# DLRM tower on one core: a twelfth one-hot table for two of the four tiles, 58 gathers, and a new step order

### Which function is being tuned?

```python
e = jnp.stack([tbl_0[ids[:, 0]], tbl_1[ids[:, 1]], ..., tbl_25[ids[:, 25]]], axis=1)
combined = jnp.concatenate([dense[:, None, :], e], axis=1)            # 512 x 27 x 128
interactions = jnp.einsum('bfd,bgd->bfg', combined, combined)
iu, ju = jnp.triu_indices(27, k=1)
z = interactions[:, iu, ju].reshape(512, -1)                           # 351 pairs
h = jnp.concatenate([z, dense], axis=1)
h = jnp.maximum(h @ W_top1 + b_top1, 0.0)                              # 479 -> 512
h = jnp.maximum(h @ W_top2 + b_top2, 0.0)                              # 512 -> 256
y = h @ W_top3
```

### What does the change do?

A twelfth table (1250 rows) is read by one-hot matmuls for tiles 2 and 3 alone; it has a `back` and no `front`. Tiles 0 and 1 still gather 15 vectors each, tiles 2 and 3 gather 14: 58 gathers. Everything that is made for this table has half width (`samples(j)`, also in the id spread and the id copy, whose edits are left out below). ScalarE copies the ids of a table one step earlier. The steps have a new order: the first line has six groups and then the front of table 9; the backs of table 11 stand between and behind the grams of tile 0; one `mlpz` more lies behind the last gram. SyncE issues both stores of a tile before its first load, with a semaphore for each half. Layer 2 uses the other half of its bank, and its last VectorE step waits for the one before.

```diff
--- before.py
+++ after.py
@@ -35,13 +35,13 @@
 ROWS = [1000, 1000, 12500, 125000, 1000, 1250, 12500, 1000, 12500, 12500, 1250, 12500, 1000, 1250,
         1250, 1000, 1000, 12500, 12500, 1250, 1250, 12500, 1250, 1000, 1000, 1250]
 N_FULL = 11
-N_LATE = 0
+N_LATE = 1
 N_ONEHOT = N_FULL + N_LATE
 SPLIT = N_FULL - 2
 ONEHOT = sorted(range(len(ROWS)), key=lambda f: ROWS[f])[:N_ONEHOT]
 GATHERED = ONEHOT[N_FULL:] + [f for f in range(len(ROWS)) if f not in ONEHOT]
 ORDER = [0] + [1 + f for f in ONEHOT[:N_FULL] + GATHERED]
-SIZES = [(4, 4, 4, 3), (4, 4, 4, 3), (4, 4, 4, 2, 1), (4, 4, 4, 2, 1)]
+SIZES = [(4, 4, 4, 3), (4, 4, 4, 3), (4, 4, 3, 2, 1), (4, 4, 3, 2, 1)]
 
 
 def group(t, g):
@@ -62,15 +62,12 @@
 
 
 SCHEDULE = """
-    onehot onehot onehot group onehot group onehot group onehot group onehot onehot group onehot
-    group front back group front
-    back group gram gram gram back gram gram gram back gram gram
-    gram gram gram gram group mlpd gram gram gram gram group group
-    mlpz mlpz mlpz mlpz group group mlp2 mlp2 mlp2 mlp2 mlpd
-    gram gram gram mlpz gram gram mlpz gram mlpz gram gram mlpz group group mlp2 mlp2 mlp2 mlp2 group mlpd
-    group group mlpz gram gram gram mlpz gram gram gram gram gram
-    mlpz mlpz mlp2 mlp2 mlp2 mlp2 mlpd
-    mlpz mlpz mlpz mlpz mlp2 mlp2 mlp2 mlp2
+    onehot onehot onehot group onehot group onehot group onehot group onehot onehot group onehot group front
+    back back front group group gram gram gram back back gram gram gram gram gram gram back group group
+    group back mlpd group gram gram gram gram gram gram group mlpz mlpz mlpz gram gram gram gram mlpz group
+    mlp2 mlpd mlp2 gram gram gram group mlp2 mlpz mlp2 mlpz gram gram group mlpz group mlpz mlp2 group mlp2
+    mlp2 gram gram gram gram mlp2 mlpd mlpz gram gram gram gram mlpz mlpz mlpz mlp2 mlp2 mlp2 mlpd mlp2 mlpz
+    mlpz mlpz mlpz mlp2 mlp2 mlp2 mlp2
 """
 OHB = 4
 
@@ -185,7 +182,7 @@
         s_ones = sem("s_ones")
         s_gram = sem("s_gram")
         s_near, s_z = sem("s_near"), sem("s_z")
-        s_store = [sem(f"s_store{i}") for i in range(2)]
+        s_store = [[sem(f"s_store{i}_{half}") for half in range(HALVES)] for i in range(2)]
         s_zt = [sem(f"s_zt{i}") for i in range(2)]
         s_h1m, s_h1 = sem("s_h1m"), sem("s_h1")
         s_h1d = sem("s_h1d")
@@ -223,6 +220,17 @@
 
         def ktiles(j):
             return ROWS[ONEHOT[j]] // TR
+
+        def samples(j):
+
+            return BACK if j >= N_FULL else slice(0, TILES * P)
+
+        def reuse(engine, j):
+
+            if j >= N_FULL:
+                engine.wait_ge(s_back, j - 2 - SPLIT + 1)
+            elif j >= 2:
+                engine.wait_ge(s_ohused, 2 * (j - 1))
 
         def half_rows(j, half):
             return half * (ktiles(j) // 2), (half + 1) * (ktiles(j) // 2)
@@ -293,16 +301,25 @@
             sp.dma_start(b2_sb[:], b2.to_broadcast([P, H2])).then_inc(s_w2, 16)
             sp.dma_start(w3_sb[:], w3.to_broadcast([P, H2])).then_inc(s_w2, 16)
             sp.wait_ge(s_ones, 1)
+
+            def store(t, half):
+
+                sp.wait_ge(s_z, HALVES * t + half + 1)
+                sp.dma_start(z_dram[t, half], z[:, t % 2, half]).then_inc(s_store[t % 2][half], 16)
+
+            def load(t, half):
+
+                sp.wait_ge(s_store[t % 2][half], 16 * (t // 2 + 1))
+                if t >= 2 and half == 0:
+                    sp.wait_ge(s_h1m, 2 * (t - 1))
+                sp.dma_start(zt[0:ZP, t % 2, half].rearrange("p q c g -> p q (c g)"), pair_rows(t, half)
+                             ).then_inc(s_zt[t % 2], 16)
+
             for t in range(TILES):
-                for half in range(HALVES):
-                    sp.wait_ge(s_z, HALVES * t + half + 1)
-
-                    sp.dma_start(z_dram[t, half], z[:, t % 2, half]).then_inc(s_store[t % 2], 16)
-                    sp.wait_ge(s_store[t % 2], 32 * (t // 2) + 16 * (half + 1))
-                    if t >= 2 and half == 0:
-                        sp.wait_ge(s_h1m, 2 * (t - 1))
-                    sp.dma_start(zt[0:ZP, t % 2, half].rearrange("p q c g -> p q (c g)"), pair_rows(t, half)
-                                 ).then_inc(s_zt[t % 2], 16)
+                store(t, 0)
+                store(t, 1)
+                load(t, 0)
+                load(t, 1)
             sp.wait_ge(s_y, TILES)
             sp.dma_start(out.rearrange("(p t) o -> p (t o)", t=TILES), y_sb[:]).then_inc(s_out, 16)
             sp.wait_ge(s_out, 16)
...
@@ -494,19 +511,17 @@
                 act.wait_ge(s_near_ids, j + 1)
                 if j >= 2:
                     act.wait_ge(s_oha, j - 1)
-                nc.scalar.activation(distance[:, j % 2, :], ids_near[:, j % TB, :], ACT.Abs,
+                nc.scalar.activation(distance[:, j % 2, samples(j)], ids_near[:, j % TB, samples(j)], ACT.Abs,
                                      bias=const_sb[0:TR, C_NEG + k - 1:C_NEG + k]).then_inc(s_dist, 1)
-                if 2 * j >= OHB:
-                    act.wait_ge(s_ohused, 2 * (j + 1) - OHB)
+                reuse(act, j)
                 act.wait_ge(s_dist, j + 1)
-                nc.scalar.activation(onehot[:, (2 * j + 1) % OHB, k // 2 - 1, :], distance[:, j % 2, :], ACT.Relu,
+                nc.scalar.activation(onehot[:, (2 * j + 1) % OHB, k // 2 - 1, samples(j)], distance[:, j % 2, samples(j)], ACT.Relu,
                                      bias=1.0, scale=-1.0).then_inc(s_oha, 1)
 
             def part_hi(j):
 
                 act.wait_ge(*loaded(j))
-                if j >= 2:
-                    act.wait_ge(s_ohused, 2 * (j - 1))
+                reuse(act, j)
                 nc.scalar.activation(table_hi[:, j % 2, 0:ktiles(j), :], table[:, j % TB, 0:ktiles(j), :],
                                      ACT.Copy).then_inc(s_hi, 1)
 
@@ -521,17 +536,22 @@
             act.wait_ge(s_const, 16)
             share(0)
             first_hi(1)
+            ids_down(1)
             n = 0
             for s in steps:
-                if s[0] in ("onehot", "front") and s[1] + 1 < N_ONEHOT:
-                    ids_down(s[1] + 1)
+                if s[0] in ("onehot", "front") and s[1] + 1 < N_FULL:
                     part_hi(s[1] + 1)
                     share(s[1] + 1)
+                if s[0] in ("onehot", "front") and s[1] + 2 < N_ONEHOT:
+                    ids_down(s[1] + 2)
                 if s in moves or s[0] == "back" and s[2] == 1:
                     n = moved(s)
                     if n not in by_dve:
                         act.wait_ge(*filled(n))
                         nc.scalar.activation(column_out(n), column_in(n), ACT.Copy).then_inc(s_act, 1)
+                    if s[0] == "back" and s[2] == 1 and N_FULL <= s[1] + 2 < N_ONEHOT:
+                        part_hi(s[1] + 2)
+                        share(s[1] + 2)
                 elif s[0] == "mlpz" and s[2] == 1:
                     t = s[1]
                     act.wait_ge(s_h1m, 2 * t + 1)
@@ -545,7 +565,7 @@
                         act.wait_ge(s_w2, 48)
                     if t >= 2:
                         act.wait_ge(s_y, t - 1)
-                    nc.scalar.activation(h2_ps[t % 2][:, 0:H2], b2_sb[:], ACT.Copy).then_inc(s_h2b, 1)
+                    nc.scalar.activation(h2_ps[t % 2][:, BACK], b2_sb[:], ACT.Copy).then_inc(s_h2b, 1)
 
         @block.vector
         def _(dve):
@@ -566,8 +586,7 @@
                 else:
                     dve.wait_ge(s_first[half], 32)
                 dve.wait_ge(*high_part(j, half))
-                if j >= 2:
-                    dve.wait_ge(s_ohused, 2 * (j - 1))
+                reuse(dve, j)
                 nc.vector.tensor_tensor(table_lo[:, j % 2, a:b, :], table[:, j % TB, a:b, :],
                                         table_hi[:, j % 2, a:b, :].bitcast(f32), ALU.subtract).then_inc(s_lo, 1)
 
@@ -577,12 +596,14 @@
                 dve.wait_ge(s_near_ids, j + 1)
                 for half in range(2):
                     h = 2 * j + half
-                    if h >= OHB:
+                    if j >= N_FULL:
+                        reuse(dve, j)
+                    elif h >= OHB:
                         dve.wait_ge(s_ohused, h - OHB + 1)
                     for c in range(k // 2 - 1 if half else k // 2):
                         row = half * (k // 2) + c
                         last = nc.vector.tensor_scalar(
-                            onehot[:, h % OHB, c, :], ids_near[:, j % TB, :], float(row), None, ALU.is_equal)
+                            onehot[:, h % OHB, c, samples(j)], ids_near[:, j % TB, samples(j)], float(row), None, ALU.is_equal)
                         if j == 0:
                             last.then_inc(s_oh0, 1)
                     if j:
@@ -592,17 +613,19 @@
             prepare(0)
             n = 0
             for s in steps:
-                if s[0] in ("onehot", "front") and s[1] + 1 < N_ONEHOT:
+                if s[0] in ("onehot", "front") and s[1] + 1 < N_FULL:
                     prepare(s[1] + 1)
```

(14 more changed lines are left out.)

### What did one profiled run look like?

The page is one execution under the profiler, slowest core; times in us unless marked ns, Lnnn a source line. Parts: engine busy times, 40 slices in busy tenths (PEclk is TensorE's granted clock), DMA queues, the critical chain, the costliest instruction groups (busy, mean ns, idle before and its releaser), DMA issues.

```text
span 105.0 us, 3480 instructions
## 1 busy us (share of the span) xinstructions
PE 97.8 (93%) x1487; PEld 82.3 (78%) x1487; DVE 56.0 (53%) x139; ACT 49.9 (48%) x86; POOL 63.8 (61%) x65
## 2 busy tenths in 40 slices
PE   4999989999999999999999989599999999899891
PEld 1347858888888788899899978599998998799790
DVE  5699969998988997999402033031120410343011
ACT  3595779999898897997130103043001332200010
POOL 5677777887777777877777777777777600000000
PEclk9999999999999999999999999999999999999999
DMA  2899998774673869995112325335423430013100
GB/s 51 234 255 279 250 242 197 233 206 100 218 229 86 267 169 261 276 288 189 50 50 56 96 65 139 94 105 131 93 56 94 117 82 0 6 50 89 29 0 1
DMA packets 10946, 14.26 MB, mean 136 GB/s; under 512 B 6018, under 2 KB 7938, under 8 KB 10932
## 3 DMA queue, kind: packets, MB, share of 16 engines
q1 hardware_dynamic: 8844, 10.01, 34.9%
q0 software_dynamic: 1920, 3.94, 14.5%
q10 hardware_dynamic: 168, 0.11, 0.7%
HBM read 13.13 MB, written 0.92 MB: 134 GB/s over the span
## 4 chain that ended last, share of the span: by engine, by line
PE 67%; DMA 15%; DVE 5%; SPq 4%; issue 4%; ACT 2%; ACTq 0%; DVEq 0%
PE h_ps L349 16%; PE gram L423 16%; PE ring L349 14%; PE h_ps L452 10%; DMA table<-tbl 8%; DMA zt<-z_dram 4%; DMA z_dram<-z 4%; PE h_ps L466 3%; PE ring L401 3%; SPq L277 3%; DVE onehot L584 2%; ACT table_hi L510 2%; PE h_ps L440 2%; PE h_ps L401 2%; PE h_ps L331 1%
## 5 line engine op out<-in xcount | busy, mean ns | idle before, releaser
L318 POOL DMA_INDIRECT emb<-tbl,ids_sb x60 | 62.4, 1039 | 19.2 <-issue 18.0
L584 DVE TENSOR_SCALAR onehot<-ids_near 125x512 fp32r<-125x512 f32 x81 | 30.2, 431 | 2.2 <-ACT ids_near L488 2.0
L534 ACT ACTIVATE cols<-ring 128x512 f32<-128x512 f32 (+3 forms) x21 | 10.4, 519 | 21.6 <-PE ring L401 11.5
L423 PE MATMUL gram<-cols 128*27 128x28 f32 x960 | 16.9, 235 | 2.3 <-issue 2.3
L423 PEld LDWEIGHTS gram<-cols 128*27 128x27 f32 x960 | 15.1, 145 | 4.1 <-issue 2.9
L614 DVE COPY z<-gram 128x224 f32<-128x224 f32 (+1 forms) x8 | 3.0, 377 | 27.9 <-PE gram L423 27.9
L571 DVE TENSOR_TENSOR table_lo<-table,table_hi 125x512 fp32r<-125x512 f32 (+1 forms) x22 | 15.4, 702 | 0.8 <-issue 0.8
L349 PE MATMUL ring<-onehot,table_hi 125*128 125x512 f32 (+1 forms) x60 | 15.8, 369 | 0.0
L349 PE MATMUL ring<-onehot,table_lo 125*128 125x512 f32 (+1 forms) x60 | 15.0, 356 | 0.1
L349 PE MATMUL h_ps<-onehot,table_hi 125*128 125x512 f32 (+1 forms) x52 | 13.3, 363 | 0.5 <-ACT table_hi L510 0.4
L452 PE MATMUL h_ps<-zt,w1z_sb 126*128 126x128 f32 (+1 forms) x96 | 13.0, 283 | 0.6 <-DMA zt<-z_dram 0.5
(11 more groups left out here) (38 smaller groups left out, 71.4 us busy)
## 6 DMA issues: line engine op xcount, KB each, us to landing
table<-tbl SPq DMA_DIRECT2D x8, 448.0 KB
table<-tbl SPq DMA_DIRECT2D x2, 560.0 KB
emb<-tbl,ids_sb POOLq DMA_INDIRECT x60, 4.4
z_dram<-z SPq DMA_DIRECT2D x8, 112.0 KB, 2.8
w1z_sb<-w1z SPq DMA_DIRECT2D x1, 756.0 KB
zt<-z_dram SPq DMA_DIRECT2D x8, 94.5 KB
cols<-dense SPq DMA_DIRECT2D x2, 256.0 KB, 5.9
w_sb<-w SPq DMA_DIRECT2D x1, 512.0 KB, 8.7
```

Source lines behind the costliest of these rows:

```text
L318: nc.gpsimd.indirect_dma_start(emb[:, t, n, :], None, tables[f], bass.IndirectOffsetOnAxis(ap=ids_sb[:, t, f:f + 1], axis=0),).then_inc(s_ ...
L423: last = nc.tensor.matmul(into[32 * q:32 * q + NF, NC * g:NC * (g + 1)], cols[:, 0:NF, at], cols[:, :, at], start=True, stop=True, tile_po ...
L534: nc.scalar.activation(column_out(n), column_in(n), ACT.Copy).then_inc(s_act, 1)
L584: last = nc.vector.tensor_scalar(onehot[:, h % OHB, c, :], ids_near[:, j % TB, :], float(row), None, ALU.is_equal)
```

### How fast was the old version?

| what | value |
|---|---|
| median of 3 runs | 108.67 us (107.83 to 112.42) |
| the profiled execution: its own time, its span | 108.67 us, 105.0 us |
| TensorE matmul busy (PE) | 97.8 us, 93% of the span |
| VectorE busy (DVE) | 56.0 us, 53% |
| ScalarE busy (ACT) | 49.9 us, 48% |
| GpSimd busy (POOL) | 63.8 us, 61% |
| share of PE in the chain that ended last | 67% |
| granted TensorE clock | 1.0 |

### Faster or slower?

Faster: a run takes 1.9% less time than it did.

| | kernel before | changed kernel |
|---|---|---|
| first comparison: median, lowest to highest | 109.86 us, 107.48 to 112.42 (12 runs) | 106.33 us, 105.17 to 106.77 (12 runs) |
| ratio | 1 | 0.9807, 95% interval 0.9737 to 0.9877 |
| repeated beside other runs of before | 109.56 us, 106.86 to 112.44 (11 runs) | 106.56 us, 105.94 to 107.14 (6 runs) |
| ratio in the repetition | 1 | 0.9885, 95% interval 0.9799 to 0.997 |
| the profiled execution: time, span | 108.67 us, 105.0 us | 106.65 us, 104.8 us |

Where the two kernels ran side by side, the change makes the kernel faster by 1 to 2%. The ratio compares undisturbed runs and is nearer to 1 than that of the medians, as the kernel before had more disturbed runs.

The account below looks back on a forecast made before the run. The prediction took TensorE to bound the kernel where the change acts. From a start of 108.3 us, 2.7 us of added work less 0.7, 0.5 and 0.4 us of filled gaps, 1.1 us more, gave 109.4 us, range 107.3 to 111.4.

Parts of the forecast that it names:

- The loads of z behind both stores keep the last store, load and MLP as they are.: On SyncE, issuing both z stores before the loads leaves the last store, load and MLP unchanged; no time was added.
- I expect it to move, not to go: On TensorE, a 1.34 us stall called issue inside a run of gram matmuls was expected to move, not disappear.
- TensorE therefore has 2.7 us more to do.: On TensorE, 20 added matmuls take 2.8 us, half an id spread 0.1 us; two dropped transposes return 0.2 us.
- Gaps that a new order can fill: TensorE gaps: 0.7 us at table 10, 0.5 before the last mlpz, about 0.4 around the last transposes.
- 1.1 us more work: The net sum on TensorE: 2.7 us added less 0.7, 0.5 and 0.4 us of filled gaps.
- The 0.7 us I had put down to table 10: At the front of table 10, slow matmuls and a short one-hot wait were counted as 0.7 us to fill.
- The 0.5 us before the last mlpz: TensorE idled 0.52 us before the last mlpz; one more mlpz behind the last gram would close that gap.
- The gathers are close to a bound.: On GpSimd, the gathers nearly bound the kernel; two fewer let the last gather start about 2.5 us earlier.
- the case that the gathers come through: The faster case: the gathers' 2.5 us come through, giving 106.3 us; chance of faster by over 2% 0.13.
- The start, 108.3 us.: Starting time for the whole kernel, taken between its median and its fastest earlier run, 0.8 us under the median.

### Why was the prediction wrong?

The prediction was 109.4 us, 107.3 to 111.4, slightly slower; the kernel came to 106.33 us, faster by 1 to 2%. The main cause, as far as the runs show it, is in two parts. First, the new step order makes room for the twelfth table: with the old steps and all the rest of the change the kernel took 109.31 us, a ratio of 1.0181 to the kernel before, while three kernels beside it that had the new steps took 106.39 to 106.95 us. Second, the kernel before loses about 2 us that the new z order alone takes away: with nothing but that put into it, its time falls to 0.9817. The two don't add up: with the new steps and the old z order the kernel took 106.39 us, and the whole change gave ratios of 0.9807 and 0.9885. What the loss of 2 us consists of stays open, and its size varies: the runs of the kernel before reach down to 105.91 us beside one set of experiments and to 107.48 us in the first comparison. The twelfth table itself brought nothing that could be measured (106.93 us without it).

Six traces show where the time lies. The second column runs from the first gram to the end of the work ahead of the last mlpz, in us; the third is the part of it in which TensorE stood inside a run of grams with no releaser in the profile, under the name issue; the last is its wait for the last load of z behind that.

| kernel | stretch | of it stalls | wait for the last load |
|---|---|---|---|
| before | 44.1 | 2.3 | 0.5 |
| before, with the new z order alone | 42.6 | 0.7 | 1.2 |
| old steps, all else changed | 45.2 | 0.3 | 2.4 |
| changed | 44.0 | 1.1 | 0.6 |
| changed, a second trace | 43.9 | 1.0 | 0.5 |
| changed, with the old z order | 43.5 | 0.5 | 0.5 |

**"The loads of z behind both stores keep the last store, load and MLP as they are."** This step failed: the prediction put the z order at nothing, and alone it takes 1.8% off the kernel before. It was read from the last tile, and only with the new steps does it hold there: TensorE waits 0.6 us for the last load where it waited 0.5 us. With the old steps, where the two stores follow each other by about 2 us, it waits 1.2 and 2.4 us. The gain lies elsewhere. In tile 0 of the kernel before, a load stood between the two stores, the stores took 3.7 and 4.4 us in a row, and the second load was issued at 66.6 us for work that ran at 69.1 us. In one run of 109.11 us, in which only two mlpz near the end had been moved, TensorE waited 1.24 us there; no other trace has that wait. What differs between the trace of the kernel before and that with the new z order is the stalls, 2.3 against 0.7 us. The largest falls in the gram run ahead of the first mlpz: 1.34 and 0.79 us in two traces with the old steps and the old z order, none in two with the old steps and the new z order. With the new steps it is there in either z order (0.54 to 1.69 us in six traces). So it is not shown that the z order removes it.

**"I expect it to move, not to go", of the stall.** The stalls do not stay the same. They come to 0.3 to 2.3 us in the ten traces, with no clear tie to a part of the change, so that the 1.2 us less of the changed kernel are one draw.

**"TensorE therefore has 2.7 us more to do."** This held nearly. The added matmuls took 1.39 and 1.20 us, and two transposes give back 0.2 us: 2.4 us. With the old steps the stretch without its stalls grew from 41.8 to 44.9 us, 0.9 us of that a wait for ScalarE behind a group. So the matmuls came nearly whole there, and the longer wait for the last load came on top.

**"Gaps that a new order can fill", 1.6 us.** The size was near, its parts were not, and that is luck. Without their stalls the stretches are 41.8 us before and 42.9 to 43.0 us with the new steps, so about 1.3 of the 2.4 us were absorbed, and this part of the sum, 1.1 us more work, came out. Of the 1.3 us, 0.7 are the mlpz of tiles 0 to 2 (9.2 us before, 8.5 us after): six matmuls take 0.86 us right behind a gram and 0.67 us elsewhere, and the new order puts fewer of them behind a gram. The 0.7 us I had put down to table 10 did not come: that wait went, and a wait of 0.7 us for ScalarE took its place. The 0.5 us before the last mlpz did not come either.

**"The gathers are close to a bound."** The place was wrong. The last gather was issued 1.9 us earlier, not 2.5, and neither kernel waits for it. With the new order and 60 gathers TensorE waited 1.32 us for the gathers of tile 2 at 62 us and 0.78 us for the copy behind them, and the kernel took 106.93 us. The table's matmuls stand where TensorE would wait, so in the new order they cost little. The prediction also named 106.3 us for the case that the gathers come through. That this is close to the measured time is chance: the gathers were not the cause, and the figure does not follow from its terms, as 2.5 us off the start of 108.3 us give 105.8 us, off the forecast 106.9 us. The Trainium skill (DMA: Bandwidth & Descriptors, "Anatomy of one DMA") puts the fixed cost of a DMA issued by GpSimd at about 2.0 us, most of it the receipt of the last write. The gathers of the kernel before took 2.6 us at the least, 4.4 us in the median and 7.4 us at most, so here the page's figure is a floor, and the spread above it is what a schedule has to leave room for.

**The start, 108.3 us.** This term was too low by 1.6 us: the twelve runs of the comparison had a median of 109.86 us and reached from 107.48 to 112.42 us, those of the changed kernel lay within 1.6 us. The three runs known before already reached from 107.83 to 112.42 us. That spread was a hint that the kernel before may lose time in ways that one trace of it doesn't show. The sum was added on top as if this loss would stay; the lowest run of the kernel before in any set was 105.91 us, and with the new z order alone, or with the new steps, the lowest runs are 105.2 to 106.4 us.

Two smaller parts were tried alone. The ids copied one step earlier: back in the old place the kernel took 106.95 us (105.58 to 107.25), a difference that can't be told from noise, though VectorE waited 1.9 us more. The distance of the last two z halves: with the last eight grams in one run the kernel took 107.01 us, 1.0033 of the kernel before beside it; its trace shows 0.86 us of stall in that run and no slow store.

### What carries over to other kernels?

Where a queue's instruction stream has store, wait, load, store, wait, load, every slow store delays the next one. Try issuing all stores that are ready before the first load that waits; it gained 1.8% here in the old step order and nothing in the new one. Look at the round trip of every tile, not only the last. Extra matmuls are free only where the engine would otherwise wait, so test the work and the order apart. If the runs of a kernel spread by 4%, one trace is one draw: compare several, and compare waits and stalls among them before a difference is put down to the change.

### What did the runs show of the hardware?

- A store of z, 112 KB, took 1.67 to 1.97 us behind 83 us in the kernel before and the changed one, but up to 4.4 us between 58 and 66 us, a stretch in which the DMA engines of the kernel before were busy 39% of the time. Near the end, too, the first of two stores took 3.56 and 3.65 us in the two kernels where the second was issued 1.9 and 2.1 us behind it, with no load between; why is not shown.
- TensorE stalls inside long runs of tiny matmuls without any semaphore there: 1.34, 0.52 and 0.46 us before, 1.09 us after, 1.69 us without the twelfth table, 0.86 us in a run of eight grams. In seven of the ten traces the stall in the gram run ahead of the first mlpz stands with the same 82 matmuls still to come. The instruction queue of the changed kernel moved 12 packets of together 0.20 MB, about 16 KB each, and the Trainium skill (Advanced Engine Details and Errata, "ISA Cache") states a line of 16 KB, 256 instructions; the size agrees. A run of 128 gram matmuls with their weight loads is 256 instructions in 2.2 us. That the stalls are late instructions is a guess that no run here tested.
- A block of matmuls costs 0.15 to 0.19 us more right behind a run of gram matmuls than behind others: 0.86 against 0.67 us for six of 128 columns, 1.39 against 1.20 us for ten of 256, 0.59 against 0.44 us for four transposes.
